# Layer 1's keys turned by VectorE blocks and the DRAM exchange instead of by TensorE

## The edit

From step 2 on, the keys of layer 1 are no longer turned by TensorE. VectorE transposes the 32x32 blocks of `kraw` right behind those of the probabilities, into a fifth tile of `pT`; the sends and the fetch of `turned_p` carry five tiles instead of four; ScalarE and VectorE split the keys from the fifth tile of `PT`. The keys of step `s + 1` travel with the probabilities of step `s - 1`. VectorE makes the low part of the new values ahead of the transposes instead of behind them. The keys of steps 0 and 1 are still turned by TensorE.

```diff
+TILES = (HPG + 1, HPG * 2)
-        dP = [... (2, 4, 32, 4, HPG * (a + 1) * 32) ...]
+        dP = [... (2, 4, 32, 4, TILES[a] * 32) ...]
+        def turned_k():
+            return PT[:, 0:TILES[0] * S].rearrange("p (q h c) -> p h q c", q=4, c=32)[:, HPG]
+        def key_by_pe(s):
+            return isinstance(s, int) and 0 <= s < 2
 # sync engine: send_p and fetch_p move TILES[a] * S columns
             def fetch_p(a, s):
                 need(sp, dve_p[a], (a + 1) * s)
+                if a == 0 and not (isinstance(s, int) and s == 0):
+                    sp.wait_ge(dve_k[0], min(s + 2, STEPS) if isinstance(s, int) else s + 2)
 # TensorE, first()
-                if live(g, b, 1):
+                if live(g, b, 1) and key_by_pe(s + 1):
                     turn_keys(g, b)
 # ScalarE, high_new_values(): the waits for kt_done at the crossing to layer 2 become waits for dve_tp[0]
 # ScalarE, first(), behind the exponentials
                 if live(g, b, 1):
-                    act.wait_ge(kt_done, s + 2)
                     need(act, sc_done[0], s)
-                    high(KHL[:, (b + 1) % 2, 0, 0:S], ps[:, B_T, 0:S]).then_inc(act_k[0], 1)
+                    if key_by_pe(s + 1):
+                        act.wait_ge(kt_done, s + 2)
+                        high(KHL[:, (b + 1) % 2, 0, 0:S], ps[:, B_T, 0:S]).then_inc(act_k[0], 1)
+                    else:
+                        act.wait_ge(p_in[0], 16 * s)
+                        high(KHL[:, (b + 1) % 2, 0, 0:S].rearrange("p (q c) -> p q c", q=4), turned_k()).then_inc(act_k[0], 1)
 # VectorE, turn_blocks_p()
+                x = dve.transpose(out[:, :, 0:HPG], pr[:, :, 0:S].rearrange("p h (k r) -> p k h r", r=32))
+                if live(g, b, 2):
+                    dve.wait_ge(act_kv[0], s + 3)
+                    x = dve.transpose(out[:, :, HPG:HPG + 1], kraw[:, b % 2, 0:1].rearrange("p j (k r) -> p k j r", r=32))
+                x.then_inc(dve_tp[0], 1)
 # VectorE, first(): the low keys are made from turned_k() instead of ps[:, B_T]
+                if kv_one(g, b):
+                    low_new_values(0, s + 2, b + 2)
                 if live(g, b, 0):
                     turn_blocks_p(0, g, b)
-                if kv_one(g, b):
-                    low_new_values(0, s + 2, b + 2)
```

More of the change, by code:

```diff
@@ L112, in build @@
         ps = top.enter_context(nc.psum_tensor("ps", [P, 8, 512], F32))
-        dP = [nc.dram_tensor(f"turned_p{a}", (2, 4, 32, 4, HPG * (a + 1) * 32), F32, kind="Internal").ap() for a in range(2)]
+        dP = [nc.dram_tensor(f"turned_p{a}", (2, 4, 32, 4, TILES[a] * 32), F32, kind="Internal").ap() for a in range(2)]
         dQK = nc.dram_tensor("turned_qk", (2, 4, 32, 4, (HPG + 2) * 32), F32, kind="Internal").ap()
@@ L279, in turned_p @@
         def turned_p(a, j):
-            return PT[:, 0:HPG * (a + 1) * S].rearrange("p (q h j c) -> p j h q c", q=4, h=HPG, c=32)[:, j]
+            if a == 0:
+                return PT[:, 0:TILES[0] * S].rearrange("p (q h c) -> p h q c", q=4, c=32)[:, 0:HPG]
+            return PT[:, 0:TILES[1] * S].rearrange("p (q h j c) -> p j h q c", q=4, h=HPG, c=32)[:, j]
+        def turned_k():
+            return PT[:, 0:TILES[0] * S].rearrange("p (q h c) -> p h q c", q=4, c=32)[:, HPG]
+        def key_by_pe(s):
+            return isinstance(s, int) and 0 <= s < 2
         def by_q(v):
@@ L354, in send_p @@
                 s = B * g + b
-                n = HPG * (a + 1) * S
+                n = TILES[a] * S
                 sp.wait_ge(dve_tp[a], s + 1)
@@ L875, in high_new_values @@
                     act.wait_ge(sc_done[0], STEPS - 4)
-                    act.wait_ge(kt_done, STEPS - 1)
+                    act.wait_ge(dve_tp[0], STEPS - 3)
                 if a == 1 and isinstance(s, int) and s == 1:
-                    act.wait_ge(kt_done, STEPS)
+                    act.wait_ge(dve_tp[0], STEPS - 2)
                 kv = ps[:, B_P1, 0:(a + 1) * 2 * HD].rearrange("p (j n) -> p j n", n=2 * HD)
@@ L1171, in turn_blocks_p @@
                     dve.wait_ge(p_out[0], 64 * STEPS)
[L1172 to L1175, removed]
+                out = pT[:, 0:TILES[a] * S].rearrange("p (k m c) -> p k m c", k=4, c=32)
+                if a == 1:
+                    dve.transpose(out, pr[:, :, :].rearrange("p h (j k r) -> p k (h j) r", j=2, r=32)).then_inc(dve_tp[1], 1)
+                    return
+                x = dve.transpose(out[:, :, 0:HPG], pr[:, :, 0:S].rearrange("p h (k r) -> p k h r", r=32))
[3 more added lines that the diff above has]
+                x.then_inc(dve_tp[0], 1)
             def turn_blocks_q(g, b):
@@ L1232, in first @@
                     dve.wait_ge(act_k[0], s + 2)
-                    low(KHL[:, (b + 1) % 2, 1, 0:S], ps[:, B_T, 0:S], KHL[:, (b + 1) % 2, 0, 0:S]).then_inc(dve_k[0], 1)
+                    keys = [KHL[:, (b + 1) % 2, i, 0:S] for i in range(2)]
+                    if key_by_pe(s + 1):
+                        low(keys[1], ps[:, B_T, 0:S], keys[0]).then_inc(dve_k[0], 1)
+                    else:
+                        high, lows_ = (k.rearrange("p (q c) -> p q c", q=4) for k in keys)
+                        low(lows_, turned_k(), high).then_inc(dve_k[0], 1)
                 if q_live(0, g, b):
```

## What the kernel has to compute

```python
def attn(hidden_states, w_qkv, w_o):        # layer 1
    qkv = hidden_states @ w_qkv
    q, k, v = ...                            # (8, 128, 8, 4, 128), (8, 128, 8, 128), (8, 128, 8, 128)
    scores = einsum('bqhgd,bkhd->bhgqk', q, k) * 128 ** -0.5
    attn = softmax(scores + bias, axis=-1)   # causal, with a slope for each head
    out = einsum('bhgqk,bkhd->bqhgd', attn, v).reshape(8, 128, 4096)
    return out @ w_o

x = layernorm(x + attn(x, w_qkv, w_o))
x = layernorm(x + xattn(x, ctx, ...))        # layer 2, not touched
x = layernorm(x + ffn(x, ...))
```

## Where the time went without the edit

| what | value |
|---|---|
| time, median of 3 runs | 1410.56 us (1409.19 to 1411.0) |
| the profiled execution | 1411.36 us, span 1409.6 us |
| TensorE busy over the span | 1367.6 us (97%) |
| TensorE, VectorE, ScalarE busy in 40 to 540 us (layer 1) | 499.61, 371.06, 264.43 of 500 us |
| waits of TensorE for another engine in 40 to 540 us | one, 1.5 us (for `PL`) |
| key turns on TensorE in 40 to 540 us | 58, of 270 ns each |
| sends of `turned_p`, first issue, eight steps apart | at 351.33 and 420.38 us |
| a step near 434 us: high keys, high queries (ScalarE) | 0.26, 0.58 us |
| the same step: low queries, low values, low probabilities (VectorE) | 0.69, 0.25, 0.67 us |

### Profiler output for the unedited kernel

One profiled execution on the slowest core, in us unless ns is written; L12 is line 12 of the kernel. 1 busy time (PEld: TensorE's weight loads), 2 busy tenths in 40 slices (PEclk: granted clock), 3 DMA queues, 4 the chain that ended last, 5 costly groups with the idle time before them and its releaser, 6 DMA issues.

```text
span 1409.6 us, 25934 instructions
## 1 busy us (share of the span) xinstructions
PE 1367.6 (97%) x7826; PEld 1198.7 (85%) x7826; DVE 1043.0 (74%) x1869; ACT 834.3 (59%) x2865; POOL 616.0 (44%) x940
## 2 busy tenths in 40 slices
PE   8899999999999999999999999999999999998896
PEld 7788888888888887878888888888888888886785
DVE  5777777777777778777777787777767778676686
ACT  4545554555555565577676776766767667666331
POOL 1313131313132237664453553544545444366767
PEclk9999999999999999999999999999999999999998
DMA  7242433333334243466666666766666666664001
GB/s 239 75 129 82 127 89 112 89 112 91 114 92 112 89 142 111 139 196 194 192 206 189 191 191 191 205 190 185 199 195 198 190 186 197 190 197 173 1 16 45
DMA packets 162806, 206.54 MB, mean 147 GB/s; under 512 B 18336, under 2 KB 115104, under 8 KB 162336
## 3 DMA queue, kind: packets, MB, share of 16 engines
q1 hardware_dynamic: 162720, 205.63, 49.8%
HBM read 129.53 MB, written 76.02 MB: 146 GB/s over the span
## 4 chain that ended last, share of the span: by engine, by line
PE 83%; POOL 5%; DVE 5%; issue 3%; ACT 2%; DMA 2%; SPq 0%; POOLq 0%; ACTq 0%
PE ps L610 22%; PE ps L535 17%; PE ps L513 11%; PE ps L496 11%; PE ps L595 9%; PE ps L569 6%; PE ps L562 3%; POOL pr L1415 1%; PE ps L662 1%; PE ps L564 1%; ACT pr L845 1%; POOL hs L1446 1%; DMA rawq<-in_wq 1%; DVE PL L1047 1%; POOL acc L1453 1%
## 5 line engine op out<-in xcount | busy, mean ns | idle before, releaser
L1413 POOL TENSOR_TENSOR pr<-pr,rsum 128x128 f32<-128x128 f32 (+1 forms) x128 | 65.6, 512 | 666.2 <-DVE rsum L1144 666.2
L610 PE MATMUL ps<-woH,OH 128*128 128x512 f32 x512 | 202.6, 396 | 2.0 <-DVE OL L1047 1.4
L845 ACT ACTIVATE pr<-ps,nbias,qsc 128x256 f32<-128x256 f32 x256 | 141.4, 562 | 105.8 <-DVE nbias L1266 103.1
L610 PE MATMUL ps<-woL,OH 128*128 128x512 f32 x512 | 201.2, 393 | 0.0
L610 PE MATMUL ps<-woH,OL 128*128 128x512 f32 x512 | 200.3, 391 | 0.0
L778 ACT ACTIVATE OH<-ps 128x512 fp32r<-128x512 f32 x128 | 76.8, 600 | 161.8 <-PE ps L595 161.7
L1415 POOL TENSOR_SCALAR pr<-pr,rsum 128x128 f32<-128x128 f32 (+1 forms) x384 | 171.2, 463 | 0.0
L1173 DVE STREAM_TRANSPOSE pT<-pr 128x512 f32<-128x512 f32 (+1 forms) x125 | 121.4, 971 | 50.2 <-POOL pr L1415 50.2
L535 PE MATMUL ps<-wkH,xH 128*128 128x256 f32 x512 | 149.9, 293 | 0.7 <-DVE VL L1047 0.7
L535 PE MATMUL ps<-wkH,xL 128*128 128x256 f32 x512 | 144.6, 282 | 0.0
L535 PE MATMUL ps<-wkL,xH 128*128 128x256 f32 x512 | 144.6, 282 | 0.0
(11 more groups left out here) (161 smaller groups left out, 4192.7 us busy)
## 6 DMA issues: line engine op xcount, KB each, us to landing
turned_p<-pT SPq DMA_DIRECT2D x244, 128.0 KB, 2.4
PT<-turned_p SPq DMA_DIRECT2D x61, 512.0 KB, 3.6
turned_qk<-qkT SPq DMA_DIRECT2D x256, 96.0 KB, 2.0
QKt<-turned_qk SPq DMA_DIRECT2D x64, 384.0 KB, 3.8
rawq<-in_wq SPq DMA_DIRECT2D x64, 256.0 KB, 3.4
rawko<-in_wo SPq DMA_DIRECT2D x64, 256.0 KB, 4.1
turned_p<-pT SPq DMA_DIRECT2D x256, 64.0 KB, 1.8
PT<-turned_p SPq DMA_DIRECT2D x64, 256.0 KB, 2.7
```

What stands on the lines that cost most here:

```text
L610: mm = pe.matmul(ps[:, B_Y, :], l, r, start=n == 0 and i == 0, stop=n == HPG - 1 and i == 2)
L845: x = act.activation(pr[:, h, :].rearrange("p (j k r) -> p k j r", j=2, k=4), keys, ACT.Exp, bias=nbias[:, h:h + 1], scale=qsc[:, b % 2, h ...
```

## On the chip

Slower: a run takes 1.3% more time than it did.

The changed kernel takes 1428.76 us (median of four runs, 1424.96 to 1432.31), against 1410.63 us before: a ratio of 1.013 (95% interval 1.010 to 1.016), about 18 us slower. The profiled execution took 1424.96 us with a span of 1423.1 us, so it is the fastest of the four, and its rows show a little less than the median difference. The two quicker runs had a mean granted clock of 0.992 and 0.993 over the span, the two others (1430.62 and 1432.31 us) 0.988 and 0.987.

What follows compares the result with a forecast made beforehand. TensorE bounded layer 1 at 8.63 us a step; the change closes a loop through the fetch, taken as 8.7 us. Over 61 steps 0.07 us each adds 4 us, about 1 us absorbed: about 1414 us, between 1402 and 1428 us.

Steps and rivals of the forecast that it cites:

- the wait that was forecast: Layer 1, ScalarE: the keys' split, which ran at 434.92, now waits for the fetch, landing at about 435.06.
- a key turn costs TensorE about 0.11 us: TensorE, layer 1: a turn delays the second matmul behind it by about 0.11 us, not its own 0.27 us.
- the loop comes to 8.8 us at the median: Layer 1, transposes through sends, fetch and splits to the next transposes: 3.2 + 2.7 + 0.3 + 0.2 + 2.4 = 8.8 us.
- costs the exchange 0.3 us: Sends and fetch in layer 1: a fifth more data was estimated to add 0.3 us to the loop.
- the transposes of the keys 0.2 us: VectorE, layer 1: transposing the keys was estimated to add 0.2 us to the loop.
- the mean loop of 8.7 us: Layer 1: 8.8 us lowered for steps whose fetch has no weight load beside it; 0.07 us a step over 8.63 us.
- the slack of the low probabilities: Layer 1, low probabilities ahead of their matmuls: their slack absorbs about 1 us of the 4 us slowdown.
- The way to the other side: Layer 1: the loop comes to less than 8.52 us, TensorE stays the limit, 1404 us; chance of faster 0.37.
- TensorE's 7 us: TensorE, layer 1: without 62 key turns it alone would save about 7 us, at 8.52 us a step.

## Looking back

### Why the prediction was wrong

The prediction was a small slowdown, 1414 us within 1402 to 1428 us; the time is 1428.76 us, 18 us over before. Two of the four runs lie inside that range (1424.96 and 1426.89 us) and two above it. The direction and the mechanism held, but the direction was given little more than the other one, 0.43 for slower and 0.37 for faster; the size did not hold.

The main cause is the wait that was forecast. The keys of the next step now come out of the same DRAM exchange as the probabilities of the step before; ScalarE waits for that fetch ahead of the keys' split (41.4 us in 50 waits from 40 to 540 us, none before), and VectorE comes to the next transposes only behind the splits that follow. That closes a loop of transposes, sends, fetch and splits of 8.77 us where it was read, while TensorE needed 8.63 us a step. With the fifth tile transposed and moved but the keys taken from TensorE, the kernel took 1411.31 us, the same as before; with the keys split unturned, so that nothing waits for the fetch, it took 1409.7 us. With one more transpose of 0.2 us in the loop it took 1442.09 us, 30 us over the kernel before.

- That a key turn costs TensorE about 0.11 us and not its 0.27 us: right. Without it the next matmul starts 0.12 us earlier.
- That the loop comes to 8.8 us at the median: right, 8.77 us by the timeline of one step. A fifth tile (a quarter more data, where the prediction wrote a fifth) costs the exchange 0.3 us as estimated, 0.1 us at the issue of the fetch and 0.2 us at its landing, and the transposes of the keys 0.2 us.
- The step that failed is the mean loop of 8.7 us, 0.07 us over the old step. It was lowered from 8.8 us since steps whose fetch has no weight load beside it should be quicker. They are hardly so: 8.76 us in the mean without a load, 8.81 us with one. The ordinary steps in the middle of layer 1, seven of eight, take 8.79 us, 0.16 us over the old 8.63 us: over 61 steps some 10 us, where 4 us were forecast. With the eighth step the mean is 8.87 us. Nor was 1 us seen to be absorbed by the slack of the low probabilities: TensorE waited 14.0 us for them from 40 to 540 us, and 1.5 us before.
- Two terms were not in the sum at all. One is the eighth step: the split of the query weights on VectorE meets GpSimd's split of the output weights and takes 1.78 us instead of 0.68 us, the softmax of the next step starts late, and the step takes 9.47 us. At seven such steps that is some 5 us. With GpSimd held back until VectorE is done the change took 1420.7 us, 11 us over before instead of 18; the difference of 7 us is rough, as the intervals of the two ratios (1.010 to 1.016 and 1.0055 to 1.011) touch. The other is the late fetch. In three steps, besides the first one and the last few of layer 1, it was issued 4.30 to 4.63 us after the first send instead of 3.24 us, and they took 9.88 to 10.09 us, together some 3.5 us over the ordinary ones; the kernel before had one as late in a step of 8.89 us, as nothing in its step waited for it. That reading is from the rows alone, and why these fetches are late stays open. The three sums are estimates from the rows of one execution, whose layer 1 grew by 16.8 us from the first send to the last.
- The way to the other side, a loop shorter than 8.52 us and a time of 1404 us, was not reached by the order of work. With the keys split behind the queries the mean step fell to 8.59 us and the time to 1411.56 us, and with the collision taken away as well to 8.54 us and 1410.06 us. Where all of TensorE's 7 us went is settled in part: about 3 us show in the middle of layer 1, and about 2.4 us are given back in its first 13 steps, four of which have a late fetch. The granted clock hides some of it: at a mean clock of 0.991 or more that last kernel took 1405.09 to 1408.19 us and the kernel before 1408.2 to 1411.23 us, but six of its ten runs had less, and only three of 13 of the kernel before.

### What to carry to other kernels

Work that was taken off the busiest engine and put on a path with a long latency cost nothing by its load here, and most of 18 us by where its result was waited for. Before such a move, add up the loop from each wait back to itself, through the order of every engine on it, and compare it with the step. A loop within 0.2 us of the step needs every step of the pattern counted, also the odd one with extra work, and not a lowered mean. Where a result comes late, put its consumer behind work in the same engine's order that doesn't need it: moving the keys' two splits behind those of the queries took the time from 18 us over the kernel before to no more than it, and the work was the same. The closed loop also paid for late transfers that the open one let pass: a fetch over 1 us late stood in a step of 10.09 us in the loop, and in one of 8.89 us without it.

### What the runs showed of the hardware

VectorE and GpSimd got in each other's way with operations that read two tiles from SBUF. The same 128x512 subtraction on VectorE took 0.68 us when it started 0.09 us ahead of GpSimd's and 1.78 us when GpSimd's had started 0.26 us ahead. So a shift of 0.35 us between the engines decided which it was. GpSimd's two subtractions took 3.00 us when they started second, and 2.56 us when VectorE's had ended. The Trainium skill, page "SBUF — State Buffer", section "SBUF: two separate sides", says that a VectorE instruction with two SBUF inputs and a GpSimd instruction that reads SBUF contend for a shared pair of ports, that the one which starts first keeps it for the whole instruction, and that the other blocks; the trace agrees, by 1.78 us beside 0.68 us.

A quarter more data in the exchange moved the landing of a fetch by 0.2 us (2.7 to 2.9 us at the median), that of a send not at all (1.8 us) and the issue of the fetch behind the sends by 0.1 us (3.15 to 3.25 us), and the kernel that moved it unused was no slower.
